# A graph and mixer layer on one core: weights resident a stage earlier, gathers issued ahead of the constants, moments and sort steps moved

**Profile.** One profiled execution on the slowest core, in us unless ns is written; L12 is line 12 of the kernel. 1 busy time (PEld: TensorE's weight loads), 2 busy tenths in 40 slices (PEclk: granted clock), 3 DMA queues, 4 the chain that ended last, 5 costly groups with the idle time before them and its releaser, 6 DMA issues. The chain is left out here.

```text
span 3353.1 us, 37533 instructions
## 1 busy us (share of the span) xinstructions
PE 2410.5 (72%) x11996; PEld 1835.7 (55%) x11996; DVE 1636.4 (49%) x3136; ACT 677.9 (20%) x983; POOL 1714.6 (51%) x1746
## 2 busy tenths in 40 slices
PE   2788888888887568699999884998998899200008
PEld 2677777777777346467666553565556556200006
DVE  8666666666665357466678882000000000002884
ACT  1122222222221123132332221111111111000005
POOL 0677777777776000122321133777777777774311
PEclk8899999999998789799999896999999999655559
DMA  5644444444443312210110104223223222214316
GB/s 188 226 130 133 130 132 130 129 132 130 130 132 108 122 58 64 81 51 32 44 51 26 51 11 89 55 55 67 48 56 59 61 54 55 38 17 178 94 51 258
DMA packets 226186, 306.46 MB, mean 91 GB/s; under 512 B 96274, under 2 KB 167720, under 8 KB 224330
## 3 DMA queue, kind: packets, MB, share of 16 engines
q0 software_dynamic: 68416, 133.35, 16.5%
q1 hardware_dynamic: 109530, 115.05, 11.2%
q10 hardware_dynamic: 48176, 57.28, 5.2%
HBM read 228.20 MB, written 77.32 MB: 91 GB/s over the span
## 5 line engine op out<-in xcount | busy, mean ns | idle before, releaser
L1942 POOL DMA_INDIRECT er<-row_dram,gi x784 | 741.8, 946 | 258.5 <-issue 215.3
L406 POOL DMA_INDIRECT xg<-xn_dram,gidx x784 | 743.8, 949 | 239.9 <-issue 235.7
L430 PE MATMUL ps_e<-we,eaT 65*128 65x256 f32 x1568 | 409.0, 406 | 81.5 <-DVE msg L553 73.2
L1996 PE MATMUL ps_em<-xT,ew 128*128 128x512 f32 (+1 forms) x832 | 374.9, 610 | 120.7 <-DMA xT<-x3T_dram 120.7
L2064 DVE TENSOR_TENSOR eo<-ps_en,eb_r 128x1024 f32<-128x1024 f32 (+1 forms) x52 | 60.5, 1163 | 768.8 <-PE ps_en L2005 768.8
L449 PEld LDWEIGHTS ps_a<-inwin,msg 128*128 128x128 f32 x3136 | 414.2, 206 | 17.6 <-ACT msg L473 5.2
L449 PE MATMUL ps_a<-inwin,msg 128*128 128x128 f32 x3136 | 413.5, 289 | 4.6 <-ACT msg L473 4.6
L553 DVE TENSOR_TENSOR msg<-ps_e,xg 128x1024 f32<-128x1024 f32 x196 | 239.0, 1220 | 281.6 <-DMA xg<-xn_dram,gidx 281.6
L430 PEld LDWEIGHTS ps_e<-we,eaT 65*128 65x128 f32 x1568 | 294.4, 198 | 147.4 <-DVE msg L553 104.7
L473 ACT ACTIVATE msg<-msg 128x1024 f32<-128x1024 f32 x196 | 207.1, 1057 | 798.9 <-DVE msg L553 766.3
L2225 PE MATMUL ps_c<-eo,dgm 128*128 128x256 f32 x294 | 68.4, 390 | 396.8 <-ACT dgm L2181 393.2
(11 more groups left out here) (288 smaller groups left out, 2682.3 us busy)
## 6 DMA issues: line engine op xcount, KB each, us to landing
eaT<-in_eaT SPq DMA_DIRECT2D x98, 256.0 KB
eo_dram<-eo ACTq DMA_DIRECT2D x48, 512.0 KB, 3.0
eo<-eo_dram SPq DMA_DIRECT2D x12, 2048.0 KB, 14.6
xg<-xn_dram,gidx POOLq DMA_INDIRECT x784, 2.8
er<-row_dram,gi POOLq DMA_INDIRECT x784
xm<-xm_dram SPq DMA_DIRECT2D x24, 512.0 KB, 4.0
erow<-none ACTq DMA_DIRECT2D x1, 10240.0 KB
erow<-er SPq DMA_DIRECT2D x196, 40.0 KB, 1.5
```

The source lines that it names most:

```text
L406: pool.indirect_dma_start(xg[:, q, b, :], None, M["xn_dram"], bass.IndirectOffsetOnAxis(ap=gidx[:, q, b:b + 1], axis=0)).then_inc(s_g[q][b ...
L430: t = pe.matmul(ps_e[h][:, b * D:(b + 1) * D], eaT[:, q, h * HB + b, :], we[:, :], start=True, stop=True)
L1942: pool.indirect_dma_start(er[:, r, b, :], None, M["row_dram"], bass.IndirectOffsetOnAxis(ap=gi[:, r, b:b + 1], axis=0)).then_inc(s_get[r], 16)
L1996: m = pe.matmul(ps_m[c][:, 0:w], w1[:, e, k, c * P:(c + 1) * P], xT[:, b, k, 0:w], start=(k == 0), stop=(k == KD - 1))
```

**Old kernel.**

- median of 3 runs (lowest to highest), us: 3352.04 (3342.94 to 3352.44)
- the profiled execution's own time, us: 3354.91
- its span, us: 3353.1
- PE busy, share of the span: 2410.5 us, 72%
- GpSimd busy: 1714.6 us, 51%
- VectorE busy: 1636.4 us, 49%
- ScalarE busy: 677.9 us, 20%
- gathers xg<-xn_dram (784, GpSimd): busy, mean, idle before: 743.8 us, 949 ns, 239.9 us, of it 235.7 us "issue"
- DMA in 58 to 62 us, in 62 to 66 us: 336 GB/s, 12 GB/s
- first mixer pass, 1100 to 1248 us: VectorE, PE busy: 80.04 us, 95.81 us

**Reference program.**

```python
xn = layernorm(x)
# graph convolution (GINE)
msg  = relu(xn[src] + edge_attr @ We + be)
z    = xn + segment_sum(msg, dst)
gnn  = layernorm(relu(relu(z @ W1 + b1) @ W2 + b2) + xn) * gamma + beta
# mixer: linear attention over all nodes, 8 heads of 32
y    = layernorm(xn) * ln1_w + ln1_b
xm   = y @ Wx.T + bx
k    = softmax(xm @ Wk.T, axis=nodes);  v = xm @ Wv.T
q    = softmax(xm @ Wq.T, axis=-1)
h    = (q @ (k.T @ v)) @ Wo.T + bo + xn
mix  = gelu(layernorm(h) @ W1.T + b1) @ W2.T + b2 + h
x    = x + gnn + mix
# mixture of 4 experts on layernorm(x), gated by graph attention over 131,072 more edges
x    = x + experts(layernorm(x), edge_index)
```

**Patch.** The node weights get one SBUF tensor (`arena`) that lives from the start to the end of the node stage; the window loop's buffers `msg`, `inwin` and `none` use the same space before the weights are loaded into it. The mixer's weights are loaded by SyncE at the end of the window stage, the node weights at the start of the mixer; the waits for them move to those stages' ends. In the window stage the first two index stagings and the first 16 gathers come ahead of the constants and of GpSimd's reduction, and the wait for that reduction moves to the end. x is normalised in place. The moments of xn are no longer taken in the first stage: one `bn_stats` of a tile is issued in each turn of the window loop, and the mixer aggregates them and takes the root at its start. In the mixer's first pass the sort step of a group is issued ahead of the group's maxima instead of behind them.

```diff
@@ build
+        parts = (("gw1", KD, D), ("gw2", KD, D), ("wo", KD, D), ("mw1", KD, HID), ("mw2", KH, D), ("wgat", KD, HC), ...)
+        M["arena"] = mid.enter_context(nc.sbuf_tensor("arena", [P, sum(k * n for _, k, n in parts)], F32))
...
             norm_and_indices(nc, A, M)
+            for name, shape in (("wx", [P, KD, D]), ("wkv", [P, 2 * P]), ("bx", [P, KD]), ("l1w", [P, KD]), ("l1b", [P, KD])):
+                M[name] = early("m_" + name, shape)
             gine_windows(nc, A, M)
@@ norm_and_indices
-        x_sb = sb("x_sb", [P, NT, D])
+        x_sb = xn
...
-                moments(xn)
-                c.done(nc.vector.tensor_copy(stat[:, :, 0], mv[:, :, 0]))
...
-                newton(stat[:, :, 1])
@@ gine_windows, SyncE, behind the loop of edge loads
+                sp.dma_start(M["wx"][:, :, :], A["WxT"].rearrange("(k p) n -> p k n", p=P)).then_inc(s_mixw, 16)
+                for name in ("bx", "l1w", "l1b"):
+                    sp.dma_start(M[name][:, :], A[name]).then_inc(s_mixw, 16)
+                sp.wait_ge(s_blank, 2)
+                for a in range(0, P, HD):
+                    sp.dma_start(M["wkv"][a:a + HD, a:a + HD], A["WkT"]).then_inc(s_mixw, 16)
...
+                sp.wait_ge(s_mixw, 16 * (4 + 3 * P // HD))
@@ gine_windows, GpSimd
-                pool.wait_ge(s_far, 1)
-                nc.gpsimd.partition_all_reduce(far[:, 1:2], far[:, 0:1], P, bass.bass_isa.ReduceOp.max).then_inc(s_most, 1)
...
-                with pool.Fori(0, S1 // 2) as i:
+                for q in range(2):
+                    gather(0, q)
+                pool.wait_ge(s_far, 1)
+                nc.gpsimd.partition_all_reduce(far[:, 1:2], far[:, 0:1], P, bass.bass_isa.ReduceOp.max).then_inc(s_most, 1)
+                with pool.Fori(1, S1 // 2) as i:
@@ gine_windows, VectorE
+                stage(0)
+                stage(1)
                 nc.vector.memset(none[:, :], 0.0).then_inc(s_none, 1)
+                nc.vector.memset(M["wkv"][:, :], 0.0).then_inc(s_blank, 1)
+                nc.vector.memset(M["wq"][:, :], 0.0).then_inc(s_blank, 1)
...
-                dve.wait_ge(s_most, 1)
-                c.done(nc.vector.tensor_copy(M["rest"][:, :], far[:, 1:2]))
...
-                stage(0)
-                stage(1)
                 with dve.Fori(0, S1 // 2) as i:
...
                         add_window(bass.ds(k, 1), 1 - q)
+                        if q == 0:
+                            nc.vector.bn_stats(M["bst"][:, bass.ds(i, 1), :].rearrange("p t s -> p (t s)"),
+                                               M["xn"][:, bass.ds(i, 1), :].rearrange("p t d -> p (t d)")).then_inc(s_stat, 1)
@@ mixer_context, SyncE: its own weights' loads become those of the node stage
-                sp.dma_start(wx[:, :, :], A["WxT"].rearrange("(k p) n -> p k n", p=P)).then_inc(s_w, 16)
...
+                for name, of in (("gw1", "gW1"), ("gw2", "gW2"), ("wo", "WoT"), ("mw1", "mW1T"), ("mw2", "mW2T"), ("wgat", "Wgat")):
+                    sp.dma_start(M[name][:, :, :], A[of].rearrange("(k p) n -> p k n", p=P)).then_inc(s_nodew, 16)
...
@@ mixer_context, TensorE
-                pe.wait_ge(s_w, 64)
-                pe.wait_ge(s_bd, 16 * 3 * P // HD)
@@ mixer_context, ScalarE
+                act.wait_ge(s_root, NT)
+                nc.scalar.activation(std[:, :], stat[:, :, 1], ACT.Sqrt, bias=M["eps"][:, 0:1]).then_inc(s_std, 1)
                 act.dma_start(M["zT_dram"], M["zT"][:, :, 0:NP]).then_inc(s_zst, 16)
@@ mixer_context, VectorE
+                for t in range(NT):
+                    r.done(nc.vector.bn_aggr(stat[:, t, :], M["bst"][:, t, :]))
+                dve.wait_ge(s_std, 1)
+                r.done(nc.vector.reciprocal(std[:, :], std[:, :]))
...
                     normal_next()
+                    while_first(i)
                     full = P if T == G else LAST
                     for c in range(KD):
                         dve.wait_ge(s_k, KD * i + (c + 1))
...
                         nc.vector.tensor_tensor(kmax[0:full, c, :], kmax[0:full, c, :], kt[0:full, c, :], ALU.max).then_inc(s_km, 1)
-                    while_first(i)
@@ nodes_and_order: the 17 loads of SyncE and the three waits for them (TensorE, ScalarE, VectorE) go
-                pe.wait_ge(s_w, 16 * 17)
...
-                act.wait_ge(s_w, 16 * 17)
...
-                dve.wait_ge(s_w, 16 * 17)
```

More of the change, by code:

```diff
@@ L132, in build @@
         M["flip"] = mid.enter_context(nc.sbuf_tensor("flip", [P, LP + 2], F32))
+        KH = HID // P
+        parts = (("gw1", KD, D), ("gw2", KD, D), ("wo", KD, D), ("mw1", KD, HID), ("mw2", KH, D), ("wgat", KD, HC), ("att", 2, HC),
+                 ("gb1", 1, KD), ("l2w", 1, KD), ("l2b", 1, KD), ("mb1", 1, KH), ("gb2", 1, D), ("bo", 1, D), ("mb2", 1, D), ("gg", 1, D), ("gb", 1, D))
+        M["arena"] = mid.enter_context(nc.sbuf_tensor("arena", [P, sum(k * n for _, k, n in parts)], F32))
+        o = 0
+        for name, k, n in parts:
+            here = M["arena"][:, o:o + k * n]
+            M[name] = here.rearrange("p (k n) -> p k n", k=k) if k > 1 else here
+            o += k * n
         with ExitStack() as first:
@@ L140, in build @@
             M["near"] = early("near", [W1E, S1 * B])
+            M["bst"] = early("bst1", [P, NT, 6])
             M["rest"] = early("rest", [P, 1], I32)
@@ L160, in norm_and_indices @@
 def norm_and_indices(nc, A, M):
-    ident, eps, xn, stat = M["ident"], M["eps"], M["xn"], M["stat"]
+    ident, eps, xn = M["ident"], M["eps"], M["xn"]
     with ExitStack() as ctx:
@@ L230, in _ @@
                     evict(n, G if n < NG else 1)
-                act.wait_ge(s_var, 2)
-                act.activation(std[:, :], mv[:, :, 1], ACT.Sqrt, bias=eps[:, 0:1]).then_inc(s_std, 1)
             @block.gpsimd
@@ L265, in _, with moments @@
                 c = Chain(dve, s_dve)
-                def moments(of, a=0, b=NT):
+                def moments(a, b):
                     for t in range(a, b):
-                        c.done(nc.vector.bn_stats(bst[:, t, :], of[:, t, :]))
+                        c.done(nc.vector.bn_stats(bst[:, t, :], x_sb[:, t, :]))
                     c.last()
@@ L300, in _ @@
                     dve.wait_ge(s_x[q], 32 if q == 3 else 16)
-                    moments(x_sb, *quarter(q))
+                    moments(*quarter(q))
                 nc.vector.memset(std[:, :], 1.0).then_inc(s_var, 1)
@@ L348, in gine_windows @@
         eaT = sb("eaT", [ED + 1, 2, B, W1E])
-        inwin = sb("inwin", [W1E, 2, B, P])
+        inwin = M["arena"][0:W1E, 2 * B * D:2 * B * (D + P)].rearrange("p (q b n) -> p q b n", q=2, b=B)
         gidx = sb("gidx", [W1E, 2, B], I32)
         xg = sb("xg", [W1E, 2, B, D])
-        msg = sb("msg", [W1E, 2, B, D])
-        ii = xg[:, 0, 0:HB, :].rearrange("p b d -> p (b d)").bitcast(I32)
+        msg = M["arena"][0:W1E, 0:2 * B * D].rearrange("p (q b d) -> p q b d", q=2, b=B)
+        ii = msg[:, 0, 0:HB, :].rearrange("p b d -> p (b d)").bitcast(I32)
         assert HB * D == S2 * B
-        none = sb("none", [P, MZ * ROWC])
+        none = M["arena"][:, 2 * B * (D + P):2 * B * (D + P) + MZ * ROWC]
         hot_hi = sb("hot_hi1", [P, 2, CB, NHI], BF16)
@@ L380, in gine_windows @@
         s_agg = sem("s_agg1")
+        s_stat = sem("s_stat1")
+        s_blank = sem("s_blank")
+        s_mixw = sem("s_mixw")
+        HD = 32
+        assert NT == S1 // 2
         LASTI = S1 // 2 - 1
@@ L393, in _ @@
                                      A["eaT"][:, bass.ds((i * 2 + q) * (B * W1E), B * W1E)]).then_inc(s_ea[q], 16)
+                sp.dma_start(M["wx"][:, :, :], A["WxT"].rearrange("(k p) n -> p k n", p=P)).then_inc(s_mixw, 16)
[4 more added lines that the diff above has]
+                    sp.dma_start(M["wkv"][a:a + HD, a:a + HD], A["WkT"]).then_inc(s_mixw, 16)
+                    sp.dma_start(M["wkv"][a:a + HD, P + a:P + a + HD], A["WvT"]).then_inc(s_mixw, 16)
+                    sp.dma_start(M["wq"][a:a + HD, a:a + HD], A["WqT"]).then_inc(s_mixw, 16)
+                sp.wait_ge(s_mixw, 16 * (4 + 3 * P // HD))
             @block.gpsimd
@@ L481, in _, with stage @@
                 c = Chain(dve, s_pre)
+                def stage(q):
+                    nc.vector.tensor_copy(gidx[:, q, :], M["src1"][:, q * B:q * B + B]).then_inc(s_gi, 1)
+                stage(0)
+                stage(1)
                 nc.vector.memset(none[:, :], 0.0).then_inc(s_none, 1)
+                nc.vector.memset(M["wkv"][:, :], 0.0).then_inc(s_blank, 1)
+                nc.vector.memset(M["wq"][:, :], 0.0).then_inc(s_blank, 1)
                 nc.vector.memset(first[:, :], 0.0).then_inc(s_hi, 1)
@@ L513, in _ @@
                 nc.vector.tensor_scalar(far[0:W1E, 0:1], far[0:W1E, 0:1], -1.0, 1.0, ALU.mult, ALU.add).then_inc(s_far, 1)
-                dve.wait_ge(s_most, 1)
-                c.done(nc.vector.tensor_copy(M["rest"][:, :], far[:, 1:2]))
-                def stage(q):
```

(50 more changed lines are left out.)

**After the run.** Faster: a run takes 2.6% less time than it did.

The kernel after takes 3263.03 us (median of 8 runs, 3261.72 to 3266.76); the kernel before took 3350.88 us beside it (8 runs, 3342.94 to 3354.90). The ratio is 0.9742 with a 95% interval of 0.9731 to 0.9752, so 88 us are gone. The profiled execution took 3265.26 us with a span of 3263.3 us; the mean granted clock of TensorE is 0.881 where it was 0.872. Busy times have hardly moved: the time came out of waits.

A forecast was written before the change was run, and what follows sets the result against it. The prediction took the end to be set by stage heads where one engine waits and the stage's chain starts later. Gains of 26 + 15.5 + 15 + 24, about 80 us, gave 3272 us, between 3242 and 3308.

The forecast's parts named there:

- Mixer weights: Mixer's start: first transpose waited 24.5 us for weights; with them resident, about 9 us remain, so 15.5 us go.
- Node weights: Node stage's start: the 16.85 us wait for weights goes, VectorE's offsets hold it about 2 us, so 15 us go.
- Sort ahead of the maxima: Mixer's first pass: sorting first hides waits for each group's first product, about half of 52.0 us, so 24 us.
- Convolution's start: Convolution: first gather at 66 instead of 93 us moves the back-to-back gathers' end; 27 less 1, so 26 us.
- The strongest way to the other side: Mixer's start: weights and zT store crowd it, early gathers stall VectorE, clock falls; all given back, 3365 us; slower: chance 0.02.

**Why the prediction was right, and which terms were mis-sized.**

The forecast was 3272 us, as a sum of four gains of together 80 us. The kernel takes 3263.03 us, 88 us less than the kernel before. The main cause is as forecast: waits of one engine for another, and of TensorE for weights, are gone. Two gains are about equally large. In the mixer's first pass, VectorE sorting ahead of the maxima of the keys instead of behind them is worth 33 to 35 us: with the sort step put back behind them alone, the kernel took 3298.24 us. Weights that are resident a stage early are worth 33 to 36 us: with both sets loaded at their own stages again, it took 3299.23 us. The convolution's earlier start gives 17 us more. The parts do not add up exactly: what came back in the runs that undid one change each, with 12 us for the moments by the traces, makes 94 us of the 88.

*Mixer weights, forecast 15.5 us: right.* The mixer's first transpose gained 16.8 us on its block's start in the traces, and 15.5 us came back when the loads were put back. The estimate of 9 us for aggregating the moments (mean and variance of xn) and taking the root was near: 7.7 us from the first memset to the first transpose.

*Node weights, forecast 15 us: right.* The first product of the queries gained 16.6 us on the node stage's start, and 17.2 us came back with the loads. VectorE's offsets took 1.45 us of TensorE's time where 2 were allowed.

*Sort ahead of the maxima, forecast 24 us: right in mechanism, too small.* The pass gained 31.9 us. VectorE had waited 52.0 us for the products of the keys, two in each group, and the forecast took "about half" for the first halves of groups with a sort step beside them. That is the term that was mis-sized: taken one by one, these first halves, 11 in number, had waited 35.2 us in the kernel before. 4.5 us of that are left, so 30.8 us went there, of 31.2 us in all. The second halves, which were to stay, gave 2.1 us: three of them had waited 1.90 us where the others waited 0.99 us or less, and afterwards one waited 1.60 us and none of the others more than 0.99 us. The granted clock of the pass rose from 0.84 to 0.94 meanwhile. With the old order alone the clock was 0.84 again and the waits were 53.2 us; with the weights late and the new order the pass took the same 104 us at 0.94. So the clock follows the order; what share of the gain it has was not measured by itself.

*Convolution's start, forecast 26 us: too large, 17.2 us at the stage's end.* The first gather of GpSimd came 26.8 us earlier, where 27 were forecast, less 1 for a wait. The step that failed is "GpSimd's gathers run back to back for the whole loop, so this start moves its end". The last gather came only 15.9 us earlier. The 10.9 us went in the first 41 us: the lead was 24.6 us at the 16th gather, 18.0 us at the 17th and 16.0 us at the 25th. GpSimd stood still for 6.37 us between the 16th and the 17th, ahead of a reduction of 0.38 us, which in the kernel before came behind a wait of 13.8 us. And ScalarE, whose relu stands between VectorE's adds and TensorE's sums in the chain that gives the gathers' buffers free, was held by the issue of a 10 MB clear for 31.35 us, so its first relu came only 9.6 us earlier. With the clear in pieces and the reduction behind the gathers, the last gather came 10.5 us earlier, most of what was lost; with the clear in pieces alone, 3.2 us earlier. So the reduction's gap is about 7 us and the clear 2 to 3 us; the reduction was not moved alone. Issuing the gathers ahead of VectorE's constants is the smaller part of this term: without it the kernel took 3268.57 us, 5.5 us more. The other 12 us are the moments that left the first stage, by the traces: the convolution's block starts at 65.20 us, not 77.36. No run put them back.

*Not in the forecast:* between the first product of the queries and the first gather of the graph attention another 10.5 us went, 8.6 of them in the node stage's loop. With the two rows that GpSimd multiplies and adds by in tensors of their own and not in the common one, 5.2 us of the 8.6 came back. That the forecast's total is so near is in part luck: this gain and the larger sort term (together 18 us more than forecast) outweighed what the convolution gave less (9 us).

*The strongest way to the other side did not come: node weights and the store of zT (the convolution's result) to DRAM crowding the mixer's start, VectorE stalled and the clock fallen, at 3365 us.* Its collision is there: SyncE's issues at the mixer's start stretched to 10.40 us for one load, the first store of xm was issued at 1101.98 us though xm was ready at 1088.8, and ScalarE waited 9.09 us for that store once. VectorE was busy with sort steps meanwhile, and in the groups that this touched it waited 1.60 us at most for the keys. With the loads out of the pass, in the run with late weights, the pass took 103.9 us against 104.1, so the crowding cost nothing. The clock rose where the rival had it fall. These lines of the kernel after show it, SyncE's issues and ScalarE in the timeline:

```profile
1084.23 10.40 SPq L1013 DMA_DIRECT2D arena<-in_gb  x1
...
1101.98 79.05 SPq L1021 DMA_DIRECT2D xm_dram<-xm  x13
```

```profile
1106.84 1.27 ACT L1121 ACTIVATE xm<-ps_x,m_bx 128x512 f32<-128x512 f32 x2 [9.09 <-DMA xm_dram<-xm]
```

What stays open: 3.4 us of the shorter node loop; the link from GpSimd's shorter operation to that loop's time; the two slow gathers at the start; and why, with the clear in pieces and the reduction behind the gathers, 10.5 us at the last gather became 4.4 us of the whole: the mixer started 8.1 us earlier, and in the one execution traced its first pass took 115.7 us in place of 111.3.

**What to carry to other kernels.**

When an engine waits for another's product at the head of each turn and has independent work for that turn, look at what ended last before each turn's first instruction, and issue the independent work ahead of it; here that took away 30.8 of the 35.2 us waited in such turns. Size the gain by adding up these waits one by one, and not as a share of their sum. Before an earlier start of a stage is counted in full at its end, follow the chain that gives its buffers free: a one-time issue or reduction that used to hide in the initial wait can now stand in the open, as the reduction and the clear did here. A load of weights that ends TensorE's first wait in a stage can be issued a stage earlier; here that was worth 33 to 36 us, and the crowding that it brought was hidden by independent work.

**What the runs showed of the hardware.**

GpSimd's first reduction behind gathers came with a gap that has no instruction in it: 6.37 us in the kernel after, 5.72 us with the clear in pieces, 6.20 us with the reduction behind all gathers, with "issue" as the releaser. The Trainium skill, "GPSIMD Engine Reference", section "2.1 Instruction dispatch", tells of a code load of about 6 us at the first call to a freshly loaded kernel, with no instruction to show for it. The gaps agree in size, but no trace here shows that they are code loads. A later reduction of the kernel after, behind tensor operations, came with 5.64 us again, so it is not the first reduction alone. With the gathers behind the constants the reduction ran at the end of a wait of 14.23 us for VectorE, and no such gap was added to that wait.

Issuing one DMA of 10,240 KB kept ScalarE for 28.95 to 31.35 us; 15 of its 64 pieces took 2.51 us in one issue, and single pieces 0.35 us. The Trainium skill, "DMA: Bandwidth & Descriptors", section "Issuing engines are not separate DMA queues", calls the sequencer's time for starting a DMA usually small beside the DMA itself. Here it was 31 us on the path of the stage's start, in a stretch (66 to 98 us) in which the DMA engines were busy throughout and moved 361 GB/s. At that rate the 10,240 KB take some 29 us, an estimate from these numbers, so the issue was not small beside the DMA, and the measurement decides.

GpSimd's 13 products of a tile with a row (12 of 128x1024 elements, one of a quarter of that) took a mean of 2029 ns with the row in the arena and 2360 ns with the row in a tensor of its own (2365 ns in the kernel before, where it had one too): the same instruction with its operand in another place.
